# The last norm moves behind a block boundary, the last 12 token tiles are routed as 8 and 4, and the softmax shift is turned in step 4

**Profile.** One profiled execution on the slowest core, in us unless ns is written; L12 is line 12 of the kernel. 1 busy time (PEld: TensorE's weight loads), 2 busy tenths in 40 slices (PEclk: granted clock), 3 DMA queues, 4 the chain that ended last, 5 costly groups with the idle time before them and its releaser, 6 DMA issues. The chain is left out here.

```text
span 691.5 us, 17739 instructions
## 1 busy us (share of the span) xinstructions
PE 561.1 (81%) x6064; PEld 402.1 (58%) x6065; DVE 373.2 (54%) x1071; ACT 368.2 (53%) x819; POOL 373.3 (54%) x520
## 2 busy tenths in 40 slices
PE   3699897899988988898886887738893999999590
PEld 1245554555655656556554665527892999999340
DVE  7746465667765766665873647314621334433183
ACT  2117475777776776676765555434750444444042
POOL 4117576775447365463458722760476177765274
PEclk8559899999998998999888665855996999999895
DMA  5976754869786889675762700104488455553442
GB/s 131 250 182 105 162 97 119 170 145 194 115 202 118 148 214 209 145 114 135 143 110 82 173 11 3 49 15 113 124 174 136 114 153 159 154 150 112 151 161 76
DMA packets 128165, 91.95 MB, mean 133 GB/s; under 512 B 26360, under 2 KB 117752, under 8 KB 128088
## 3 DMA queue, kind: packets, MB, share of 16 engines
q1 hardware_dynamic: 123544, 81.56, 53.5%
q0 software_dynamic: 4544, 9.38, 4.5%
HBM read 52.14 MB, written 38.24 MB: 131 GB/s over the span
## 5 line engine op out<-in xcount | busy, mean ns | idle before, releaser
L947 DVE TENSOR_REDUCE row_max<-bank 128x4 f32<-128x512 f32 (+1 forms) x256 | 168.4, 669 | 142.1 <-PE bank L657 139.2
L832 ACT ACTIVATE probs<-bank 128x512 f32<-128x512 f32 (+1 forms) x256 | 149.5, 596 | 80.7 <-PE bank L664 78.2
L1125 POOL TENSOR_SCALAR_AFFINE_SELECT probs<-probs 128x512 f32<-128x512 f32 x128 | 80.2, 635 | 70.1 <-ACT probs L832 69.7
L657 PE MATMUL bank<-k_pack,q_pack 48*128 48x128 bf16 (+1 forms) x1024 | 107.0, 233 | 11.7 <-ACT probs L832 5.4
L657 PEld LDWEIGHTS bank<-k_pack,q_pack 48*128 48x128 bf16 x1024 | 63.6, 101 | 81.9 <-issue 58.2
L664 PE MATMUL bank<-q_pack,k_pack 50*128 50x128 bf16 (+1 forms) x1024 | 107.9, 237 | 0.4 <-ACT probs L832 0.4
L1467 ACT ACTIVATE hidden<-bank,b_all 128x256 f32<-128x256 f32 x156 | 64.8, 472 | 77.6 <-PE bank L1404 77.0
L1414 PEld LDWEIGHTS bank<-w_all,hidden 128*128 128x128 f32 x624 | 76.3, 193 | 4.7 <-issue 2.7
L1414 PE MATMUL bank<-w_all,hidden 128*128 x624 | 76.7, 277 | 1.9 <-DVE count_all L272 1.8
L1404 PE MATMUL bank<-x_t,w 128*128 128x256 f32 x312 | 76.8, 391 | 0.1
L1629 POOL DMA_INDIRECT result_dram<-result,where x54 | 51.9, 960 | 42.5 <-DVE result L1536 31.2
(11 more groups left out here) (274 smaller groups left out, 966.0 us busy)
## 6 DMA issues: line engine op xcount, KB each, us to landing
q_pack<-q_dram SPq DMA_DIRECT2D x64, 192.0 KB, 5.4
w<-in_L_xattn_e_w SPq DMA_DIRECT2D x39, 256.0 KB, 2.6
q_dram<-q_parts SPq DMA_DIRECT2D x16, 384.0 KB, 3.3
k_pack<-k_dram SPq DMA_DIRECT2D x32, 192.0 KB, 4.6
k_pack<-k_dram SPq DMA_DIRECT2D x32, 180.0 KB, 4.1
q_dram<-q_parts SPq DMA_DIRECT2D x16, 256.0 KB, 3.4
f_y<-result_dram SPq DMA_DIRECT2D x16, 256.0 KB, 6.0
x_rows<-rows_dram SPq DMA_DIRECT2D x27, 130.0 KB
```

The costliest lines, as they stand in the source:

```text
L657: mm = nc.tensor.matmul(bank[:, i * keys_n:(i + 1) * keys_n], q_pack[r0:r0 + ROWS, r_n, a, j_n * SQ:(j_n + 1) * SQ], k_pack[r0:r0 + ROWS, ...
L832: nc.scalar.activation(probs[0:keys, n % 2, 4 * u:4 * u + 4].rearrange("p h q -> p (h q)"), t_bank[u % 2][0:keys, :], ACT.Exp, scale=SCORE ...
L947: v.tensor_reduce(row_max[:, h % 2, j, NAT_SIDE[u], 4 * (u // 2):4 * (u // 2) + 4], n_bank[u % 2][:, 0:4 * keys].rearrange("p (h k) -> p h ...
L1125: gp.affine_select(out=p, in_=p, compare_op=ALU.is_ge, fill=0.0, base=0, pattern=[[0, 4], [1, SQ]], channel_multiplier=-1).then_inc(select ...
```

**Old kernel.**

| what | value |
|---|---|
| runs, median (lowest to highest) | 700.01 us (688.75 to 702.2) |
| profiled execution, its span | 693.32 us, 691.5 us |
| busy TensorE, VectorE, ScalarE, GpSimd | 81%, 54%, 53%, 54% |
| granted TensorE clock, mean | 0.858 |
| TensorE busy within 30 to 460 us | 367.8 of 430 us |
| TensorE busy within 540 to 640 us | 100 of 100 us |
| padding rows, issue to landing | 8.4 us (median of 8) |
| rows of a first block, issue to landing | 2.7 us |
| issue of a late scatter on GpSimd, and the gap to the next | 0.96 us, 0.30 us |

**Computes.**

```python
x = _layernorm(x + _attn(x, x, x, ...sa..., True), ln1_g, ln1_b)
x = _layernorm(x + _attn(x, encoder_output, encoder_output, ...ca..., False), ln2_g, ln2_b)
x = _layernorm(x + _moe(x, router_w, router_b, e_w1, e_b1, e_w2, e_b2), ln3_g, ln3_b)

def _moe(x, rw, rb, w1, b1, w2, b2):
    router_weights = jax.nn.softmax(xf @ rw + rb, axis=-1)
    topw, topi = jax.lax.top_k(router_weights, K)            # K = 2 of E = 8
    topw = jax.nn.softmax(topw, axis=-1)
    combine = jnp.zeros((T, E), xf.dtype).at[jnp.arange(T)[:, None], topi].add(topw)
    h = jax.nn.gelu(jnp.einsum('td,edf->etf', xf, w1) + b1[:, None, :], approximate=False)
    eo = jnp.einsum('etf,efd->etd', h, w2) + b2[:, None, :]
    return jnp.einsum('etd,te->td', eo, combine)
```

**Patch.** The slots end three earlier, so the last group's norm (scale, offset, gain, bias) is no longer done in attention: a class `Closing` does it at the head of the second block. The single late router becomes `third` (8 tiles) and `fourth` (4 tiles, counted from the third's totals). The padding writes are spread between the loads of first blocks 4 and 8 to 11. `turn_shift` and its copy move from steps 2 and 3 to step 4.

```diff
-FIRST_SLOT, END_SLOT = -11, UNITS + 6
+FIRST_SLOT, END_SLOT = -11, UNITS + 3
...
-                if u == 1:
-                    if 0 <= (h := n // 2 + 1) < UNITS // 2 and n % 2 == 0:
-                        turn_shift(h)
...
                 if u == 3:
+                    if 0 <= (h := n // 2 + 1) < UNITS // 2 and n % 2 == 0:
+                        turn_shift(h)
                     for i, kind, g in groups_at(TURN_AT, n):
                         turn_source(i, kind, g)
...
                 if u == 2:
                     for i, kind, g in groups_at(KEY_AT, n - 1):
                         keys_second(i, kind)
+                if u == 3:
                     if 0 <= (h := n // 2 + 1) < UNITS // 2 and n % 2 == 0:
                         copy_shift(h)
-                if u == 3:
...
+class Closing:
...
+    def deviation(self, nc, pool):
+        gp = nc.gpsimd
+        gp.tensor_scalar(self.var_eps[:], self.mean_var[:, :, 1], EPS, None, ALU.add).then_inc(self.step, 1)
...
+        gp.tensor_tensor(self.offset[:], self.neg_mean[:], self.rstd[:], ALU.mult).then_inc(self.ready, 1)
+
+    def normalise(self, nc, act):
+        act.wait_ge(self.ready, 1)
+        for j in range(GB):
+            op = nc.scalar.activation(self.x[:, j], self.total[:, j], ACT.Identity, bias=self.offset[:, j:j + 1], scale=self.rstd[:, j:j + 1])
+        op.then_inc(self.z_done, 1)
+
+    def gain(self, nc, pool):
...
+        gp.tensor_tensor(self.x, self.x, rows(self.gain_rows), ALU.mult).then_inc(self.step, 1)
+        pool.wait_ge(self.step, 4)
+        gp.tensor_tensor(self.x, self.x, rows(self.add_rows), ALU.add).then_inc(self.done, 1)
...
+    third = Router(nc, sb, sb("third_slot", [128, TOPK, THIRD_TILES], i32), sem, "third", EARLY_TILES, SPLIT, x2_all, tables, rows_dram, counts_early,
+                   staged("third", THIRD_TILES), xb, yb[0][:, 0:64], yb[1][:, 0:64], yb[1][:, 64:128], early_router)
+    fourth = Router(nc, sb, sb("fourth_slot", [128, TOPK, GB], i32), sem, "fourth", SPLIT, NTILE, x2_all, tables, rows_dram, counts_third,
+                    staged("fourth", GB), [yb[1], yb[1]], yb[0][:, 64:96], yb[1][:, 0:32], yb[1][:, 32:64], third)
...
+            def load_and_pad(n, r):
+                load_first(n, r)
+                if is_block(n, r, 4):
+                    sp.wait_ge(consts, CONSTS)
+                    sp.dma_start(rows_dram[NULL_ROW:NULL_ROW + SPARE * BLK].rearrange("(a p) r -> p a r", p=128),
+                                 pad[:, E_:PADS].rearrange("p n a r -> p (n a) r")).then_inc(padded, 16)
+                if is_block(n, r, 8):
+                    sp.wait_ge(last_count, 1)
+                if n == 2:
+                    for e in (2 * r, 2 * r + 1):
+                        pad_expert(e)
...
+            first_turns(sp, load_and_pad)
             sp.wait_ge(table_done, 1)
             sp.wait_ge(padded, 16 * (E_ + 1))
-            router.await_(sp, "scattered", 16 * TOPK * LATE_TILES)
+            fourth.await_(sp, "scattered", 16 * TOPK * GB)
             late_turns(sp, load_late)
...
                     if is_block(n, r, 1):
-                        router.counts()
+                        third.counts()
+                    if is_block(n, r, 3):
+                        wait(pe, plain_done, 2)
+                        fourth.counts()
                     up(*follower(n, r))
                 if is_block(n, r, 0):
-                    router.await_(pe, "shift_done", 1)
+                    fourth.logits(0)
+                    fourth.await_(pe, "shift_done", 1)
...
             turn(0, 0)
             turn(0, 1)
             up(0, 0)
+            pe.wait_ge(closing.done, 1)
+            fourth.turn(0)
             first_turns(pe, body)
...
-            router.scatter(range(LATE_TILES))
+            third.scatter(range(THIRD_TILES))
+            fourth.scatter(range(GB))
```

More of the change, by code:

```diff
@@ L346, in fill, with attention @@
         v.tensor_copy(rows, self.row_f[:]).then_inc(done, 1)
-def attention(nc, ctx, t, x2_all, banks, tables, rows_dram, counts_early, counts_tab, early_done, shared, keep_sem):
+def attention(nc, ctx, t, x2_all, banks, tables, rows_dram, counts_early, counts_tab, early_done, shared, keep_sem, closing):
     sb = lambda n, s, d=fp32: ctx.enter_context(nc.sbuf_tensor(n, s, d))
@@ L366, in attention @@
     bo_rows = both("bo_rows", [128, D])
-    ln_g_rows, ln_b_rows = both("ln_g_rows", [128, D]), both("ln_b_rows", [128, D])
+    ln_g_rows, ln_b_rows = [sb("ln_g_rows", [128, D]), closing.gain_rows], [sb("ln_b_rows", [128, D]), closing.add_rows]
     res_rows = both("res_rows", [128, D])
@@ L372, in attention @@
     mask = sb("mask", [128, 4, SQ], bf16)
-    minus_half = sb("minus_half", [128, GB])
+    minus_half = closing.minus_half
     ctx_in = [sb(f"ctx_in{i}", [SK, GB, D]) for i in range(2)]
@@ L389, in attention @@
     heads_t = sb("heads_t", [128, 2, SQ])
-    summed = [[sb(f"summed_{k}{i}", [SQ, GB, D]) for i in range(2)] for k in ("self", "cross")]
+    summed = [[sb("summed_self0", [SQ, GB, D]), sb("summed_self1", [SQ, GB, D])], [sb("summed_cross", [SQ, GB, D]), closing.total]]
     stats = sb("stats", [SQ, 2, 6])
-    mean_var = [sb(f"mean_var{i}", [SQ, GB, 2]) for i in range(3)]
+    mean_var = [closing.mean_var, sb("mean_var1", [SQ, GB, 2]), sb("mean_var2", [SQ, GB, 2])]
+    assert CLOSES[CROSS, G - 1] == UNITS - 1 and (len(NORM_GROUPS) - 1) % 3 == 0 and G % 2 == 0
     var_eps, rstd, neg_mean, offset = ([sb(f"{n}{i}", [SQ, GB]) for i in range(2)] for n in ("var_eps", "rstd", "neg_mean", "offset"))
@@ L1216, in attention, with __init__, mixture @@
     return second_router
-def mixture(nc, ctx, t, x2_all, counts_tab, rows_dram, out, banks, shared, tables, counts_early, early_done, early_router):
+class Closing:
+    def __init__(self, sb, sem, x2_all):
+        self.x = x2_all[:, NTILE - GB:NTILE, :]
+        self.x2_all = x2_all
+        self.total, self.mean_var = sb("closing_sum", [SQ, GB, D]), sb("closing_mean_var", [SQ, GB, 2])
+        self.var_eps, self.rstd, self.neg_mean, self.offset = (sb(f"closing_{n}", [SQ, GB]) for n in ("var_eps", "rstd", "neg_mean", "offset"))
+        self.minus_half = sb("minus_half", [128, GB])
+        self.gain_rows, self.add_rows = sb("closing_gain", [128, D]), sb("closing_add", [128, D])
+        self.step, self.ready, self.z_done, self.done = (sem(f"closing_{n}") for n in ("step", "ready", "z_done", "done"))
+    def deviation(self, nc, pool):
+        gp = nc.gpsimd
+        gp.tensor_scalar(self.var_eps[:], self.mean_var[:, :, 1], EPS, None, ALU.add).then_inc(self.step, 1)
+        gp.tensor_scalar(self.neg_mean[:], self.mean_var[:, :, 0], -1.0, None, ALU.mult).then_inc(self.step, 1)
+        pool.wait_ge(self.step, 2)
+        gp.tensor_tensor(self.rstd[:], self.var_eps[:], self.minus_half[:], ALU.pow).then_inc(self.step, 1)
+        pool.wait_ge(self.step, 3)
+        gp.tensor_tensor(self.offset[:], self.neg_mean[:], self.rstd[:], ALU.mult).then_inc(self.ready, 1)
[5 more added lines that the diff above has]
+    def gain(self, nc, pool):
+        gp = nc.gpsimd
+        rows = lambda tile: tile[:].unsqueeze(1).to_broadcast([128, GB, D])
+        pool.wait_ge(self.z_done, 1)
+        gp.tensor_tensor(self.x, self.x, rows(self.gain_rows), ALU.mult).then_inc(self.step, 1)
+        pool.wait_ge(self.step, 4)
+        gp.tensor_tensor(self.x, self.x, rows(self.add_rows), ALU.add).then_inc(self.done, 1)
+def mixture(nc, ctx, t, x2_all, counts_tab, rows_dram, out, banks, shared, tables, counts_early, early_done, early_router, closing):
     sb = lambda n, s, d=fp32: ctx.enter_context(nc.sbuf_tensor(n, s, d))
@@ L1230, in mixture @@
     LAST = BLOCKS - 1
-    LATE_TILES = NTILE - EARLY_TILES
-    LATE_GROUPS = LATE_TILES // GB
-    NG = LATE_TILES * E_
     LATE = BLOCKS - EARLY
+    THIRD_GROUPS, THIRD_TILES = 2, 2 * GB
+    SPLIT = EARLY_TILES + THIRD_TILES
+    assert SPLIT + GB == NTILE
     pad = sb("pad", [128, PADS, NT2, ROW])
-    router = Router(nc, sb, sb("late_slot", [128, TOPK, LATE_TILES], i32), sem, "late", EARLY_TILES, NTILE, x2_all, tables, rows_dram, counts_early,
-                    [sb(f"late_rows{k}", [128, LATE_TILES, ROW])[:] for k in range(TOPK)],
-                    xb, yb[0][:, 0:NG], yb[1][:, 0:NG], yb[1][:, NG:2 * NG], early_router)
+    staged = lambda name, tiles: [sb(f"{name}_rows{k}", [128, tiles, ROW])[:] for k in range(TOPK)]
+    counts_third = sb("counts_third", [128, E_])
+    third = Router(nc, sb, sb("third_slot", [128, TOPK, THIRD_TILES], i32), sem, "third", EARLY_TILES, SPLIT, x2_all, tables, rows_dram, counts_early,
+                   staged("third", THIRD_TILES), xb, yb[0][:, 0:64], yb[1][:, 0:64], yb[1][:, 64:128], early_router)
+    fourth = Router(nc, sb, sb("fourth_slot", [128, TOPK, GB], i32), sem, "fourth", SPLIT, NTILE, x2_all, tables, rows_dram, counts_third,
+                    staged("fourth", GB), [yb[1], yb[1]], yb[0][:, 64:96], yb[1][:, 0:32], yb[1][:, 32:64], third)
```

(89 more changed lines are left out.)

**After the run.** The kernel now needs 3.0% less time.

The changed kernel takes 674.06 us (median of 4, 670.57 to 676.97) where the kernel before takes 701.11 us; the ratio is 0.970 (95% interval 0.966 to 0.975). Ratios here are of fast runs alone and so not the quotients of the medians (0.961 for these two), as three of the four runs of the kernel before, 700.01 to 702.29 us, lie over 1.5% above its fastest, 688.75 us. In a later session on another chip it took 668.62 us against 692.66, a ratio of 0.965 (0.959 to 0.970). The forecast was 686 us, 674 to 698: the direction is right, and the time lies at the lower edge of the range. The profiled execution took 676.79 us with a span of 675.0, 16.5 us less than the span before, which was itself one of the shorter runs of its kernel.

The account below looks back on a forecast made before the run. Three places were taken to bound the kernel: the block boundary, the late blocks' wait for scatters, and TensorE's waits at the shift's turn. 700 - 6.4 - 4 - 4 = 685.6 us; predicted 686 us, range 674 to 698 (8 in 10).

Parts of the forecast that it names:

- The boundary: Between first and second block: with the last norm behind the boundary, everything after moves 6.4 us forward.
- handover of 3.6 us: At the block boundary: TensorE starts the second block 3.6 us after the last norm ends.
- The late blocks' start: Second block: late blocks wait for the last of 24 scatters; split router and earlier padding gain 4 us net.
- Earlier padding: Second block: with padding written earlier the last scatter lands in 4 to 5 us, saving about 5 us.
- two routings: Second block: VectorE and TensorE do two routings in turn, starting scatters 1 us later than the boundary alone would.
- The shift: Attention: turn of the shift in step 4 removes most of TensorE's waits there; 4 us gained net.
- 25.7 us of waits: Attention, turn of the shift: TensorE waited 19.9 us for split maxima and 5.8 us for the bank.
- 21 us for the key projection: Attention: key projection waits for the copy behind the last exponential, 1.5 us in each of some 14 slots.
- The forecast's rival: Attention: shift too late two slots on; with key projection's wait, 32 turns cost 26 us: 716 us; slower by over 2%: 0.08.

**Why the prediction was right in direction and short in size.**

The change made the kernel 3.0 to 3.5% faster, 21 to 24 us. The main cause is that TensorE's turn of the softmax shift stands later in its order, where GpSimd's split of the maxima is mostly done. With that move alone the kernel before went from 691.06 to 679.13 us, and with it alone taken out of the changed kernel the time was 684.58 us. The second cause is the last norm behind the block boundary, 9 us. Up to the first late block the split of the router and the spread of the padding cancel each other. The forecast was 14.4 us in three terms; two were too small and one too large, so the total came nearer than the terms did.

**The boundary: right mechanism, 6.4 us forecast, 9.0 measured.** The forecast let everything move by the distance from the norm's end to the last statistics, and kept a handover of 3.6 us behind it. That handover is the end of GpSimd's drain. Each engine ends a block with a drain; these are the rows of the kernel before and of the changed one:

```profile
L1677 DVEq DRAIN  x1: 220/220/220, 459.7 to 459.7; - x1
L1677 POOLq DRAIN  x1: 4491/4491/4491, 465.1 to 465.1; - x1
```

```profile
L1747 POOLq DRAIN  x1: 4481/4481/4481, 450.6 to 450.6; - x1
L1747 DVEq DRAIN  x1: 220/220/220, 454.2 to 454.2; - x1
```

Before, GpSimd finished last: its drain of 4.5 us ran to 469.6, 3.3 us behind its last instruction, and the block began at 469.86. Now it has its last work at 451.71 us, the drain runs to 455.1 beside the last statistics, which end at 454.32, and the block begins at 455.33. The drain still ends last; in a second profile of the changed kernel it ends 1.5 us behind the statistics, and the boundary takes 1.8 us. With the norm alone put back, the kernel took 681.94 us and the boundary 10.0 us again.

**The late blocks' start: 4 us forecast, nothing measured.** Earlier padding was to save about 5 us, and did: 11.5 us down to 6.6 from the last scatter's issue to the first late block. With the padding in one lump again that stretch was 10.7 us; there the last padding write, not a scatter, landed last. The step that failed is the estimate that two routings start the scatters 1 us later. They start 5.1 us later, 27.3 us into the block instead of 22.2, since the second matmuls of the first block, whose result the places of the rows wait for on VectorE, now stand behind the logits and the exponential of the last group: TensorE was idle for 5.27 us there and then took 3.78 us for 16 matmuls instead of 2.05, as the granted clock was 0.50 there (473 to 477.5 us), the level of 1.2 GHz. Both sums meet: 64.1 us from the block's start to the first late block, 63.9 before.

The price of the split shows alone where the padding is one lump with either router: 68.3 us with the split, 63.9 and 61.7 without. The change without the split was not run.

In the kernel before the last scatter, issued by GpSimd, landed in 9.2 us beside SyncE's padding writes; with these spread it landed in 3.3 us in one profile and 3.5 in another. The Trainium skill, page "DMA: Bandwidth & Descriptors", section "Issuing engines are not separate DMA queues", says that DMAs of all issuing engines run on the same 16 engines and interleave; the trace agrees by the 9.2 us against 3.3.

A term was left out: after 12.0 us of idleness TensorE began the first late block at a granted clock of 0.50 (534 to 538 us, 1.2 GHz), after 2.15 us of it at 1.00 (520 to 524 us, 2.4 GHz), and the stretch to the end took 155.5 us instead of 157.7. Over eight profiles it took 155.5 to 156.8 us behind 2.2 to 3.1 us of idleness, and 157.7 to 158.8 us behind 8.0 to 12.0.

**The shift: right in direction, 4 us forecast, 10 to 14 measured.** The forecast took 25.7 us of waits away, of which 3.7 were waits of weight loads and not of matmuls, and charged 21 us for the key projection, which shares a bank with the turned shift and so waits for its copy: 14 waits of 1.5 us. This charge failed. The key projection waits 12 times for 0.7 us, 8.4 us. The copy stands on ScalarE behind one exponential of 0.60 us only, and takes 0.36 us itself. Attention, from the first to the last exponential, takes 400.0 and 400.2 us with the turn in step 2, and 386.9 to 394.1 us in five profiles with it in step 4, on average 10.4 us less; by the times it is 11.9 to 13.5 us on the kernel before and some 14 us or more on the changed one (0.990 against 0.970). The waits named by the forecast account for part of it: those at the turn went from 22.0 us (19.9 for the maxima, 2.1 for the bank) to 3.9, the key projection's from 0 to 8.5, and those for the shift's DMA from 1.7 to 4.8, which is 6.5 us less in all. But other waits grew in their place. Between the first and the last exponential, the kernel before and the same kernel with the shift in step 4 show (length, then busy time and count of matmuls; the third number from the end is the granted clock):

```profile
51.60:451.60 400.00, 340.38 (x4801) 226.42 (x4800) 248.65 (x673) 264.37 (x581) 229.97 (x353) 0.88 0.61 128
49.30:439.80 390.50, 332.86 (x4801) 222.54 (x4800) 248.04 (x674) 262.55 (x580) 230.65 (x354) 0.90 0.63 135
```

TensorE's idle time fell from 59.6 to 57.6 us only, and the time in which it was busy with the same 4801 matmuls by 7.5. So it is in all profiles that have these records whole: 59.4 and 59.6 us idle and 340.4 and 340.8 busy with the turn in step 2, 57.4 to 58.3 idle and 328.6 to 332.9 busy in step 4, 58.7 and 330.8 in step 3, at granted clocks of 0.88 against 0.90 to 0.91. Over the whole span the clock was 0.853 to 0.889 in thirteen runs of the kernel before (middle 0.863) and 0.873 to 0.888 in four with the move alone. The gain thus reads as matmuls that run shorter, 7.5 to 12 us, more than as less waiting, 1 to 2 us; this is the term that the forecast left out. (The ends of matmuls are modelled in the profile, so the border between the two is rough.) The runs show that the move brings both; by what way it raises the clock stays open. The forecast's rival, that the shift would come too late for its unit, is there in the 3.1 us more of waits for the shift's DMA only.

**What to carry to other kernels.**

An engine that works in program order should meet an instruction that depends on a slow chain of others as late as the consumer allows, not as soon as its input could be there: one step of the schedule was worth 2% here, and the second step nothing more, for it took from one wait what it gave to another. Don't take such a gain from the sum of waits alone: compare TensorE's busy time and granted clock over the stretch as well. At a block boundary, look at which engine ends last and what its end costs: work of GpSimd that is moved across is worth its own time and the part of the drain that another engine then covers. And where a split in two stages frees one resource sooner, follow the first stage to its first issue: it was 5 us later here.

**What the runs showed of the hardware that was not expected.**

GpSimd's drain at the end of a block takes 4.5 us (4476 to 4499 ns in eight profiles), some 3.4 us of it behind its last instruction; VectorE's takes 0.22 us, TensorE's 0.54 to 0.85 us, ScalarE's 0.31 or 1.67 us. The Trainium skill, page "VectorE: DVE Perf Modes", section "The DRAIN you can't avoid", tells of boilerplate DRAINs of about 12 ns on every engine; the rows here, once for each engine at the end of the block and 0.22 to 4.5 us long, are of another kind.

The granted clock from 30 to 60 us differs between executions of the same program: 0.53 of full speed in one profile of the changed kernel and 0.62 in the other, and over eight profiles it goes from 0.53 to 1.00. Against the kernel before, one profile of the changed kernel showed the shift's move as 5.9 us of attention, the other as 13.1, and the times of the move alone say 11.9 to 13.5: a term of this size should be taken from times and from more than one profile.
